# Routing cut in two passes, the steps behind attention in smaller pieces, and a third bank for the maxima

## The chip, the core and the metric

One core of a Trainium2 chip runs the whole program. The metric is the device time of one launch in microseconds. Engines are named as the profile names them: PE (TensorE, with PEld for its weight loads), DVE (VectorE), ACT (ScalarE), POOL (GpSimd), SP (SyncE, which here only issues transfers). PE's sums land in PSUM, which has eight banks of 128 x 512 f32.

## What is computed

Sixteen images of 256 channels and 512 positions go through three parts, one behind the other (shapes as in the reference, norms and reshapes cut):

```python
# 1: non-local convolution block
attn = softmax(einsum('bno,bom->bnm', theta, phi)); y = einsum('bnm,bmo->bno', attn, g)
x = bn(einsum('co,bno->bcn', w_w, y) + w_b) + x
# 2: t is (16, 512, 256); causal attention with 16 heads of 16
t = t + attn(ln(t)) @ w_out + b_out
# 3: experts choose their tokens
u = ln(t)
Sm = swapaxes(softmax(einsum('bsh,eh->bse', u, Wg)), 1, 2)     # (16, 8, 512)
G, I = top_k(Sm, 128)                                          # per image and expert
h1 = gelu(einsum('bekh,ehf->bekf', u[I], W1) + b1)
t = t.at[I].add(G * (einsum('bekf,efh->bekh', h1, W2) + b2))
```

The part called routing is `top_k`: for each of 16 x 8 = 128 rows (an image and an expert) the 128 largest of 512 gates, with their places.

## The kernel before

Four functions with a block of engine programs each run one after the other: `prepare_weights` and `project` (part 1 and the queries, keys and values, written to DRAM), `attend` (attention, and all that turns its result into gates), `route` (the top 128) and `run_experts`. Each engine runs its own instructions strictly in the written order; semaphores tie the engines together. A block ends when all its engines are through.

`attend` runs images b = 0 to 15. An image has eight steps j (a pair of heads each, `PAIRS`), a step has five fills f (`FILLS`); a fill is one bank of scores. The scores are computed twice. The first time (`find_max`, L906 on PE) they go to `s1_ps`, two banks, from where DVE takes the row maxima (L1076); `LEAD` = 5 steps ahead of use. Every other step closes a quad of heads: DVE turns the 32 columns of maxima (L1086), cuts them into a high and a low bf16 part (L1090, L1091), and SP writes both as extra rows into the stacked queries. The second time (`scores`, L922) the product thus comes with its maximum taken off, into two banks of `s2_ps`; ACT takes the exponential (L1054), POOL masks it (L1218). PE multiplies the probabilities by the values of the quad before (`values`, L936: one of four pieces beside fills (0,2), (0,4), (1,1) and (1,3) of a pair of steps), ACT copies the sum (L1043), PE turns it back (`turn_values`, L949), DVE divides by the sums (`normalise`, L1098 and L1100).

What follows attention for an image lies in the steps of later images, `back` on PE and ACT, `residual`, `norm` and `gates` on DVE. In two banks of `back_ps`: eight transposes of the attended tokens (L959, at the end of step 3 of the next image), one ACT copy of both banks (L1027), all eight matmuls by `w_out` in one row (L966, end of step 4; 16 records, since an f32 matmul leaves two), the sum with the input and its statistics on DVE (L1113 to L1123, beside step 5's fills), the deviation on POOL (L1200, L1201), the normalised tokens on DVE (L1134, step 6), eight transposes (L973), one ACT copy (L1030), the gate product (L980, step 7), and in the image after that the turned gates (L986) and their softmax on DVE (L1144 to L1155).

`route` is DVE alone between two transposes: sixteen rounds of MAX8, FIND_INDEX8 and MATCH_REPLACE8 over 128 x 512 (L1264 to L1266) take eight maxima each.

`run_experts` loops over 8 experts and, in each, 4 groups of 4 images. The first transfer of weights (`load(0)`) starts with the block. POOL gathers the chosen tokens two groups ahead (L1379), PE transposes them (`tokens`, L1417), DVE cuts them in two fp32r parts (L1544, L1547), PE multiplies by W1 (`first`, L1431), ACT writes the gelu twice (L1492), DVE forms the low part (`hidden`, L1571), PE multiplies by W2 (`second`, L1447), DVE adds bias and weights (`outputs`, L1592, L1595), POOL adds the rows into DRAM (L1391). PE's order in a group g is first(g+1), tokens(g+2), second(g); DVE's is hidden(g+1), tokens(g+2), outputs(g).

## Time and profile before

| What | us |
|---|---|
| three runs, median (lowest, highest) | 2073.59 (2071.01, 2080.71) |
| the profiled execution, own time | 2076.89 |
| its span | 2075.2 |
| setup and `project` | 0 to 470.7 |
| `attend`: maxima of the first five steps alone | 470.7 to 490.7 |
| `attend`: up to the last row maximum | 490.7 to 1175.4 |
| the rest of `attend` and `route` | 1175.4 to 1262.6 |
| `run_experts` | 1262.6 to 2075.2 |

Over the span PE is busy 90%, DVE 62%, ACT 48%, POOL 40%. Those shares are means over stages of different kinds, so the table is read by stage: in each, which engine is it that the others wait for.
### The profile page before, as it was taken

How to read it: one execution, taken by the hardware profiler on the slowest of the kernel's cores; microseconds unless marked ns; L12 is line 12 of the kernel's file. 1: busy time of each engine (PE TensorE's matmuls, PEld its weight loads, DVE VectorE, ACT ScalarE, POOL GpSimd, SP SyncE). 2: the span in 40 equal slices, each digit the busy share in tenths (PEclk: the TensorE clock that was granted, in tenths of full speed). 3: DMA queues.
4: the chain of work that ended last, by engine and by line, in shares of the span. 5: the costliest groups of instructions: out<-in, count | busy, mean ns of one | idle time of the engine just before them, and what ended most of it. 6: DMA issues, size and time to landing. Idle time of an engine off the chain costs nothing. (4 is left out here: it accounts for less than half of the span.)

```text
span 2075.2 us, 33837 instructions
## 1 busy us (share of the span) xinstructions
PE 1869.8 (90%) x12215; PEld 1299.7 (63%) x12215; DVE 1295.3 (62%) x4064; ACT 986.5 (48%) x1714; POOL 835.5 (40%) x1169
## 2 busy tenths in 40 slices
PE   6999999968999999999999933999999999999996
PEld 3667776652444444444444422888888898889985
DVE  3565666638878877888888656454555555555553
ACT  1455544433556555556556612454445544454430
POOL 2455555553333333333333302344445444444421
PEclk9999999977999999999999976999999999999997
DMA  2266666673454454445444213242333333332356
GB/s 67 92 214 216 215 212 209 203 263 104 113 146 133 122 136 122 133 113 144 133 124 132 74 41 112 33 90 42 84 67 71 65 62 69 67 89 42 46 159 213
DMA packets 181694, 247.40 MB, mean 119 GB/s; under 512 B 29197, under 2 KB 144406, under 8 KB 175383
## 3 DMA queue, kind: packets, MB, share of 16 engines
q1 hardware_dynamic: 155604, 210.74, 33.2%
q0 software_dynamic: 24576, 33.57, 9.9%
q8 instruction: 97, 1.59, 0.3%
q10 hardware_dynamic: 1348, 0.93, 0.1%
q14 instruction: 69, 0.57, 0.1%
HBM read 127.20 MB, written 117.44 MB: 118 GB/s over the span
## 5 line engine op out<-in xcount | busy, mean ns | idle before, releaser
L1076 DVE CUSTOM_DVE_ANT_0 sums_seen<-s_ps,future 128x512 bf16<-128x512 f32 (+3 forms) x1024 | 446.5, 485 | 113.6 <-PE s_ps L906 111.0
L1054 ACT ACTIVATE prob<-s_ps 128x512 f32<-128x512 f32 x640 | 363.0, 599 | 292.5 <-PE s_ps L922 287.8
L1218 POOL TENSOR_SCALAR_AFFINE_SELECT prob<-prob 128x256 f32<-128x256 f32 (+1 forms) x640 | 231.7, 363 | 452.8 <-ACT prob L1054 442.8
L1447 PE MATMUL out_ps<-w_part,h_part 128*128 128x256 f32 x3072 | 365.7, 280 | 10.9 <-DVE out_part L1592 10.9
L1431 PE MATMUL h_ps<-exT_part,w_part 128*128 128x512 f32 x1536 | 363.4, 396 | 7.0 <-DVE exT_part L1547 7.0
L1447 PEld LDWEIGHTS out_ps<-w_part,h_part 128*128 128x128 f32 x3072 | 358.1, 189 | 12.5 <-DVE out_part L1592 12.5
L1391 POOL DMA_INDIRECT acc<-out,rows x128 | 201.9, 1577 | 404.5 <-DVE out L1595 394.5
L1431 PEld LDWEIGHTS h_ps<-exT_part,w_part 128*128 128x128 f32 x1536 | 289.5, 190 | 69.8 <-DVE exT_part L1547 7.6
L1492 ACT ACTIVATE h_raw<-h_ps,b 128x512 f32<-128x512 f32 x256 | 176.3, 688 | 311.2 <-issue 202.2
L906 PE MATMUL s_ps<-k_stack,q_stack 96*128 96x512 bf16 (+3 forms) x1024 | 261.4, 318 | 61.4 <-DVE mx L1076 47.3
L1571 DVE TENSOR_TENSOR h_part<-h_raw,h_part 128x512 fp32r<-128x512 f32 x256 | 177.2, 692 | 197.7 <-ACT h_part L1492 197.7
L922 PE MATMUL s_ps<-q_stack,k_stack 98*128 98x512 bf16 (+3 forms) x1024 | 252.4, 309 | 5.9 <-ACT prob L1054 5.5
L906 PEld LDWEIGHTS s_ps<-k_stack,q_stack 96*128 96x128 bf16 x1024 | 75.3, 99 | 268.9 <-DVE mx L1076 223.2
L936 PE MATMUL o_ps<-prob,v 128*32 128x512 f32 (+3 forms) x2048 | 203.7, 472 | 0.0
L1379 POOL DMA_INDIRECT ex<-u_dram,rows x128 | 142.5, 1114 | 86.3 <-DVE b L1536 47.7
L1492 ACT ACTIVATE h_part<-h_ps,b 128x512 fp32r<-128x512 f32 x256 | 174.4, 681 | 0.0
L1592 DVE TENSOR_TENSOR out_part<-out_ps,b 128x256 f32<-128x256 f32 x128 | 54.0, 422 | 161.3 <-PE out_ps L1447 161.3
L922 PEld LDWEIGHTS s_ps<-q_stack,k_stack 98*128 98x128 bf16 x1024 | 92.7, 101 | 58.5 <-ACT prob L1054 16.7
L1503 ACT CAST w_part<-w_raw 128x1024 fp32r<-128x1024 f32 x32 | 31.9, 1048 | 120.6 <-PE out_ps L1447 73.9
L936 PEld LDWEIGHTS o_ps<-prob,v 128*32 128x32 f32 x2048 | 41.4, 110 | 71.1 <-issue 56.2
L1076 DVE DVE_READ_ACCUMULATOR2_ANT mx<- 128x1 f32 x1024 | 84.5, 83 | 0.0
L627 DVE SCALAR_TENSOR_TENSOR qk_rest<-side_ps,qk_b,qk_parts 128x512 f32<-128x512 f32 x64 | 48.1, 751 | 56.4 <-ACT qk_parts L544 56.4
(182 smaller groups left out, 2304.4 us busy)
## 6 DMA issues: line engine op xcount, KB each, us to landing
qk_dram<-qk_parts SPq DMA_DIRECT2D x64, 384.0 KB, 3.4
q_stack<-qk_dram SPq DMA_DIRECT2D x32, 768.0 KB, 6.3
k_stack<-qk_dram SPq DMA_DIRECT2D x32, 768.0 KB, 8.8
qk_dram<-qk_parts SPq DMA_DIRECT2D x64, 256.0 KB, 3.4
v_dram<-v_out SPq DMA_DIRECT2D x16, 1024.0 KB, 5.8
v<-v_dram SPq DMA_DIRECT2D x16, 1024.0 KB, 5.7
w_raw<-in_W SPq DMA_DIRECT2D x16, 1024.0 KB, 5.9
x_in<-in_x SPq DMA_DIRECT2D x16, 512.0 KB, 6.8
```

What stands on the lines that cost most here:

```text
L906: mm = pe.matmul(s1_ps[:, x, col:col + (t + 1) * P], qst[slot][0:SCORE_ROWS, h, t * P:(t + 1) * P], kst[slot][0:SCORE_ROWS, h, 0:(t + 1) * ...
L922: mm = pe.matmul(s2_ps[:, x, col:col + N - kb * P], kst[slot][:, h, kb * P:(kb + 1) * P], qst[slot][:, h, kb * P:N], start=True, stop=True)
L936: mm = pe.matmul(oT_ps[i * DV:(i + 1) * DV, kb * P:N], v[slot][:, kb, 4 * quad + i, :], prob[:, (2 * quad + g // FILLS) % SLOTS, g % FILLS ...
L1054: nc.scalar.activation(prob[:, j % SLOTS, f, :], s2_ps[:, (j * FILLS + f) % 2, :], ACT.Exp, scale=DK ** -0.5).then_inc(s.e_done, 1)
L1076: last = nc.vector.tensor_tensor_reduce(spare[2 * x + n][:, 0:size], s1_ps[:, x, col:col + size], keep.future[:, N - size:N], 1.0, MASKED, ...
L1218: nc.gpsimd.affine_select(out=block, in_=block, compare_op=ALU.is_ge, fill=0.0, base=0, pattern=[[0, len(cols)], [1, P]][2 - len(block.sha ...
L1379: pool.indirect_dma_start(out=ex[g % 2][:, i, :], out_offset=None, in_=keep.u2_dram[:, :], in_offset=bass.IndirectOffsetOnAxis(ap=rows[slo ...
L1391: pool.indirect_dma_start(out=keep.acc[:, :], out_offset=bass.IndirectOffsetOnAxis(ap=rows[slot][:, G * g + i:G * g + i + 1], axis=0), in_ ...
L1431: mm = pe.matmul(h_ps[:, f % H_BANKS, :], w1[a][:, k, f * P:(f + 1) * P], exT[g % 2][c][:, k, :], start=(k == 0 and i == 0), stop=(k == KC ...
L1447: mm = pe.matmul(out_ps[:, i % 2, 0:C], h1[g % 2][a][:, f, i * P:(i + 1) * P], w2[c][:, f, :], start=(f == 0 and j == 0), stop=(f == FB - ...
L1492: nc.scalar.activation(dst, h_ps[:, f % H_BANKS, :], ACT.Gelu_apprx_tanh, bias=b1[slot][:, f:f + 1]).then_inc(s.gelu_done, 1)
L1571: nc.vector.tensor_tensor(h1[g % 2][1][:, f, :], h1_raw[:, f % STAGES, :], h1[g % 2][0][:, f, :], ALU.subtract).then_inc(s.h_ready, 1)
```

## The change

Three things are done at once. In `attend`, `s1_ps` gets a third bank, for which `back_ps` gives up one of its two. What used two banks of `back_ps` at once now goes in halves through one: four transposes, an ACT copy, four transposes, an ACT copy; the product with `w_out` in four pieces of two matmuls; each at a named place (step, fill). The normalised tokens are formed by ACT (`norm`, with a shift that POOL works out), the two bf16 parts of the maxima by POOL (`split_max`); the normalised tokens, their transposes and the gates move by an image, to the steps 0 to 4 of the image after next. Routing is cut: rows of images 0 to 11 (96 of 128) are picked on DVE beside the steps 3 to 7 of the last image and behind it, the 32 rows of images 12 to 15 beside the first three groups of the first expert, whose fourth group (`LATE`) waits for them. The first expert's weights are loaded in step 3 of the last image. Some constants give up their memory at the end of `project` to make room.

```diff
+FIRST_IMAGES = 12
 def attend(nc, sems, keep, first, w):
+    S1_BANKS = 3
+    TURN_ATTENDED, READ_ATTENDED = ((3, 2), (3, 4)), ((3, 3), (4, 0))
+    BACK = ((4, 1), (4, 4), (5, 3), (6, 0))
+    RESIDUAL = ((5, 0), (6, 1), (5, 2), (5, 4), (6, 3), (7, 1), (7, 3))
+    NORM = ((0, 1), (0, 3), (1, 0), (1, 2))
+    TURN_NORMED, READ_NORMED = ((1, 3), (2, 0)), ((1, 4), (2, 1))
+    GATE_PRODUCT, READ_GATES, TURN_GATES, EXP_GATES = (2, 2), (2, 3), (3, 0), (3, 2)
+    GATES = ((3, 1), (3, 3), (3, 4), (4, 0))
+    PICKS = [(j, f) for j in range(3, 8) for f in (1, 4)][:9]
-        s1_ps = m.psum("s1_ps", [P, 2, 512])
+        s1_ps = m.psum("s1_ps", [P, S1_BANKS, 512])
-        back_ps = m.psum("back_ps", [P, 2, 512])
+        back_ps = m.psum("back_ps", [P, 512])
 @block.tensor
-                if past(b, 1) or j * FILLS + f >= 2:
-                    pe.wait_ge(s.max_done, n - 1)
+                if n >= S1_BANKS:
+                    pe.wait_ge(s.max_done, n - S1_BANKS + 1)
+            def turn_attended(b, slot, k):
+                if k == 0:
+                    pe.wait_ge(s.o_read, QUADS * (b + 1))
+                    if b >= 1:
+                        pe.wait_ge(s.gate_step, 4 * b - 2)
+                else:
+                    pe.wait_ge(s.aT_ready, KC * b + k)
+                for t in range(NB):
+                    mm = pe.transpose(back_ps[:, t * P:(t + 1) * P], attn[slot][:, t, k * P:(k + 1) * P], keep.ident[:, :])
+                mm.then_inc(s.aT_done, 1)
+            def project_back(b, t):
+                if t == 0:
+                    pe.wait_ge(s.aT_ready, KC * (b + 1))
+                if t == 2:
+                    pe.wait_ge(s.t2_ready, 2 * b + 1)
...
                     nc.scalar.activation(prob[:, j % SLOTS, f, :], s2_ps[:, (j * FILLS + f) % 2, :], ACT.Exp,
                                          scale=DK ** -0.5).then_inc(s.e_done, 1)
+                    if b >= 1 and (j, f) in READ_ATTENDED:
+                        read_turned(b - 1, READ_ATTENDED.index((j, f)))
+                    if b >= 2 and (j, f) in NORM:
+                        norm(b - 2, NORM.index((j, f)))
...
             def end():
                 normalise(B - 1, 1, QUADS - 2)
+                pick(9)
+                normalise(B - 1, 1, QUADS - 1)
+                pick(10)
...
             def inverse_deviation(b):
                 wait_apart(pool, s.mv2_ready, b + 1, keep.passed)
+                link = chain(pool, s.rstd2_step, 2, b)
+                nc.gpsimd.tensor_scalar(shift[:, :], mv[:, :, 0], -1.0, None, ALU.mult)
...
             def mask(b, j):
 
                 for f in range(FILLS):
+                    if (j, f) == (0, 0) and b >= 2:
+                        inverse_deviation(b - 2)
-def route(nc, sems, keep):
...
+def pick_eight(nc, keep, link, r, rows):
+    now, after = keep.left[r % 2][0:rows, :], keep.left[1 - r % 2][0:rows, :]
+    eight = slice(8 * r, 8 * r + 8)
+    link(nc.vector.max(keep.top[0:rows, eight], now))
+    nc.vector.max_index(keep.index[0:rows, eight], keep.top[0:rows, eight], now)
+    link(nc.vector.match_replace(after, keep.top[0:rows, eight], now, -1.0))
 def run_experts(nc, sems, keep, w, out_dram):
+    LATE = FIRST_IMAGES // G
             def group(e, slot, turn, g, left):
                 if left > 0:
                     first(*following(e, slot, turn, g))
+                if e == 0 and g == LATE - 2:
+                    pe.wait_ge(s.max_step, 2 * ROUNDS + 1)
+                    pe.wait_ge(s.out_step, G * (LATE - 2))
+                    turn_picked(pe, keep, REST, out_ps[:, 0, 0:REST], out_ps[:, 0, P:P + REST], s.routed_out)
+                    pe.wait_ge(s.rowT_ready, 2)
+            ROUNDS_AT = ((0, 1), (0, 4), (0, 7), (1, 1), (1, 3), (1, 5), (1, 7), (2, 0), (2, 2), (2, 4), (2, 6))
```

On PE, beside steps 3 and 4 of a middle image, before: `back_ps<-ident,attn` are the transposes of the attended tokens, `back_ps<-wout,attnT` their product with `w_out`.

```order
L922 MATMUL s_ps<-q_stack,k_stack 128x384
L922 MATMUL s_ps<-q_stack,k_stack 128x128
L959 MATMUL back_ps<-ident,attn 128x128 x8
L906 MATMUL s_ps<-k_stack,q_stack 128x256 x2
...
L936 MATMUL o_ps<-prob,v 32x256 x4
L949 MATMUL o_ps<-ident,oT 128x128 x4
L966 MATMUL back_ps<-wout,attnT 128x256 x8
L906 MATMUL s_ps<-k_stack,q_stack 128x512
```

And the same steps after the change:

```order
L990 MATMUL back_ps<-ident,attn 128x128 x4
L936 MATMUL s_ps<-k_stack,q_stack 128x384
L936 MATMUL s_ps<-k_stack,q_stack 128x128
L952 MATMUL s_ps<-q_stack,k_stack 128x384
L952 MATMUL s_ps<-q_stack,k_stack 128x128
L966 MATMUL o_ps<-prob,v 32x128 x4
L936 MATMUL s_ps<-k_stack,q_stack 128x256 x2
L952 MATMUL s_ps<-q_stack,k_stack 128x384
L952 MATMUL s_ps<-q_stack,k_stack 128x128
L990 MATMUL back_ps<-ident,attn 128x128 x4
...
L999 MATMUL back_ps<-wout,attnT 128x256 x2
```

The eight transposes stand as four and four with one fill between them, and the eight matmuls by `w_out` as two at a time.

On DVE, at the start of the first expert, before (`w_part` is the low part of the weights, `h_0_part` the low part of the hidden values of group 0):

```order
L1555 TENSOR_TENSOR w_part<-w_raw,w_part 128x1024 x4
L1544 CAST exT_part<-exT_ps 128x512 x2
L1547 TENSOR_TENSOR exT_part<-exT_ps,exT_part 128x512 x2
L1571 TENSOR_TENSOR h_0_part<-h_raw,h_0_part 128x512 x8
L1544 CAST exT_part<-exT_ps 128x512 x2
```

And after, from the second cut of the weights on:

```order
L1684 TENSOR_TENSOR w_part<-w_raw,w_part 128x1024 x2
L1363 MAX top_gates<-gates_left 32x8
L1364 MAX_INDEX top_index<-top_gates,gates_left 32x8
L1365 MATCH_REPLACE gates_left<-top_gates,gates_left 32x512
L1363 MAX top_gates<-gates_left 32x8
L1364 MAX_INDEX top_index<-top_gates,gates_left 32x8
L1365 MATCH_REPLACE gates_left<-top_gates,gates_left 32x512
L1673 CAST exT_part<-exT_ps 128x512 x2
L1676 TENSOR_TENSOR exT_part<-exT_ps,exT_part 128x512 x2
L1700 TENSOR_TENSOR h_0_part<-h_raw,h_0_part 128x512 x2
L1363 MAX top_gates<-gates_left 32x8
L1364 MAX_INDEX top_index<-top_gates,gates_left 32x8
```

Rounds of the second routing pass now stand ahead of the first tokens and between the pieces of the hidden values.

## Rows read from the trace of the kernel before

**Rows 1.** Windows by stage: us, each engine's busy us, granted clock, DMA share, GB/s

```profile
574.10:1165.60 591.50, 547.00 (x4178) 253.71 (x4174) 478.60 (x2174) 345.49 (x625) 204.41 (x547) 0.95 0.47 129
1175.40:1262.60 87.20, 35.24 (x275) 19.46 (x273) 49.56 (x135) 20.40 (x37) 11.85 (x30) 0.73 0.09 31
1262.60:1343.30 80.70, 64.11 (x368) 56.23 (x369) 37.13 (x66) 35.61 (x53) 28.33 (x23) 0.85 0.33 89
```

**Rows 2.** Windows of ten fills: image 0, then one of a later image

```profile
511.40:520.40 9.00, 8.81 (x73) 3.46 (x69) 7.94 (x38) 6.04 (x12) 3.63 (x11) 1.00 0.77 189
870.70:883.80 13.10, 11.07 (x78) 4.45 (x77) 11.84 (x51) 6.23 (x11) 4.89 (x12) 0.87 0.25 82
```

**Rows 3.** Timeline of PE in one image: start, us, instruction, idle before and releaser

```profile
854.28 1.07 PE L936 MATMUL o_ps<-prob,v 128*32 128x512 f32 x8
...
856.26 0.64 PE L936 MATMUL o_ps<-prob,v 128*32 128x256 f32 x8
856.83 0.66 PE L949 MATMUL o_ps<-ident,oT 128*128 128x128 f32 x4
857.33 0.38 PE L906 MATMUL s_ps<-k_stack,q_stack 96*128 96x512 bf16 x1
857.54 0.38 PE L922 MATMUL s_ps<-q_stack,k_stack 98*128 98x256 bf16 x2
...
867.23 3.62 PE L966 MATMUL back_ps<-wout,attnT 128*128 128x256 f32 x16
...
878.95 1.94 PE L936 MATMUL o_ps<-prob,v 128*32 128x512 f32 x8
```

**Rows 4.** Timeline of ACT in the same image

```profile
852.77 0.58 ACT L1043 COPY oT<-o_ps 128x512 f32<-128x512 f32 x1
853.24 1.75 ACT L1054 ACTIVATE prob<-s_ps 128x512 f32<-128x512 f32 x3
...
857.96 0.60 ACT L1054 ACTIVATE prob<-s_ps 128x512 f32<-128x512 f32 x1 [0.95 <-PE s_ps L922]
```

**Rows 5.** Timeline of DVE in the same image

```profile
855.71 0.56 DVE L1076 CUSTOM_DVE_ANT_0 sums_seen<-s_ps,future 128x384 bf16<-128x384 f32 x1 [0.81 <-PE s_ps L906]
...
857.46 0.18 DVE L1090 CAST mrow<-mxT 128x32 bf16<-128x32 f32 x1
857.67 0.19 DVE L1091 TENSOR_TENSOR mrow<-mxT,mrow 128x32 bf16<-128x32 f32 x1
857.78 0.25 DVE L1098 RECIPROCAL rden<-o_ps 128x16 f32<-128x16 f32 x1
```

**Rows 6.** Groups of ACT by line, in `project`: count, busy us, mean ns

```profile
L524 ACT ACTIVATE ln_u<-x,ln_shift,ln_rstd 128x256 f32<-128x256 f32 x48 | 24.9, 590 | 3.8 <-POOL ln_shift L704 3.8
```

**Rows 7.** Groups of POOL by line, in `attend`

```profile
L1201 POOL TENSOR_TENSOR ln_rstd<-ln_rstd,minus_half 128x4 f32<-128x4 f32 x14 | 14.6, 1039 | 1.2
```

**Rows 8.** Timeline of DVE in `route`: starts of the first two rounds

```profile
1225.94 0.69 DVE L1264 MAX8 top_gates<-gates_left 128x8 f32<-128x512 f32 x1
...
1228.12 0.69 DVE L1264 MAX8 top_gates<-gates_left 128x8 f32<-128x512 f32 x1
```

**Rows 9.** Timeline of DVE at the start of the experts

```profile
1268.75 2.36 DVE L1555 TENSOR_TENSOR w_part<-w_raw,w_part 128x1024 fp32r<-128x1024 f32 x2 [5.57 <-ACT w_part L1503]
...
1275.04 1.28 DVE L1544 CAST exT_part<-exT_ps 128x512 fp32r<-128x512 f32 x2
...
1288.83 0.69 DVE L1571 TENSOR_TENSOR h_part<-h_raw,h_part 128x512 fp32r<-128x512 f32 x1 [0.68 <-ACT h_part L1492]
```

**Rows 10.** Timeline of PE at the start of the experts

```profile
1296.09 12.85 PE L1431 MATMUL h_ps<-exT_part,w_part 128*128 128x512 f32 x48 [3.60 <-DVE exT_part L1547]
...
1343.31 11.15 PE L1431 MATMUL h_ps<-exT_part,w_part 128*128 128x512 f32 x48
```

**Rows 11.** Timeline of POOL at the start of the experts

```profile
1265.03 0.97 POOL L1379 DMA_INDIRECT ex<-u_dram,rows  x1 [0.30 <-issue]
...
1268.81 1.99 POOL L1379 DMA_INDIRECT ex<-u_dram,rows  x1 [0.30 <-issue]
```

## What the change is predicted to do

> **What bounds the kernel now.** I read the windows by stage first, then windows of ten fills, then the timelines of PE, ACT and DVE in one image, and last the stretch from the last row maximum to the fourth group of the first expert. The experts are left aside beyond that group: PE is busy there without gaps, and the change touches nothing of it.
>
> In thirteen images of attention an image takes 591.5 / 13 = 45.5 us, with PE busy 92%, DVE 81% and ACT 58% [rows 1]. None of them is full, so two of them wait for each other. A plain pair of steps shows how: 9.0 us, of which DVE works 7.94 [rows 2]. PE needs less: its starts are 0.22 us apart for the two products of a fill, 0.57 for a 256-column values piece, 0.5 for the turn, about 1.0 for the 512-column piece [rows 3]; with 0.8 and 0.4 for the two pieces between, ten fills cost 4.4 + 2.7 + 0.5 = 7.6. DVE then stands once per pair for 0.81 [rows 5]: with two banks it has at most two fills of 0.65 in hand while PE makes the 512-column piece. So a plain pair is DVE's 7.94 plus one gap of 0.8 to 0.9. The two other pairs of an image are worse: all matmuls by w_out stand in one row of 3.6 [rows 3], DVE runs dry and must catch up, PE then waits for it, and the granted clock falls: 0.87 in that pair, with a values piece at 1.94 in place of 1.07 [rows 2, 3].
>
> The second bound is the routing: from the last row maximum to the experts 87.2 us pass in which PE is busy 35 and DVE 50 [rows 1]. A round takes 1228.12 - 1225.94 = 2.18 [rows 8], sixteen of them 35.
>
> **Part 1: the images.** DVE loses the cast and the subtraction of the maxima, 857.78 - 857.46 = 0.32 per quad [rows 5], and the norm. With a third bank the 0.81 goes, as three fills of 0.65 cover PE's longest absence. A plain pair falls from 9.0 to about 8.0; PE's 7.6 is then late next. PE's work for an image is 4 x 7.6 plus the pieces behind attention: 3.5 for w_out, some 0.9 for each of two lots of transposes, 0.8 for the gates, so 36.5. That is the lower end for an image.
>
> What PE waits for in the new order decides the rest. Each half goes through the one bank as PE, ACT, PE, and the next PE piece stands one fill behind the first. From a score product to its exponential 857.96 - 857.54 = 0.42 pass [rows 3, 4], an exponential in a row costs 1.75 / 3 = 0.58, a 512-column copy 0.58 [rows 4]. So the copy is done 0.42 + 0.58 + 0.58 = 1.6 after the product started, and PE, with 0.22 for its product and 0.44 for one fill more, stands 0.9. That happens at (2,0) and (4,1). At (3,4) a values piece lies between, 0.5. At (3,2) PE waits for DVE to read the gates, 0.5; at (1,3) for the fourth norm, 0.4. Further, at (0,1) ACT waits for POOL: after the last mask POOL now does four small ones in a chain, of which the power alone is 1.04 [rows 7], 2.0 in all; ACT stands 0.8, adds a norm of 24.9 / 48 = 0.52 [rows 6], and PE's fifth product is 1.2 late. Steps 6 and 7 carry the residual sums on DVE and end 0.7 later than PE's work. With 0.2 of waiting left in each pair the sum is 36.5 + 3.2 + 1.2 + 0.7 + 0.8 = 42.4. The same way of counting gives 8.6 for the plain pair that takes 9.0, so I add 0.6: 43.0, or 2.5 less per image. For thirteen images that is 32; image 0 has four plain pairs, 4; image 1 and the first steps of image 15 together 4. **Sum: -40.** Bounds: 36.5 (all waits hidden) gives -125, and five hand-overs of 1.7 instead of 0.65 give +30 (below).
>
> Moved off DVE and put at nothing: the two halves of the maxima on POOL, which is busy 35% of an image [rows 1]; they are due two pairs later, and SP's eight row writes fit between. If that cover failed, the scores of the quad would wait.
>
> **Part 2: the last image and the first pass.** DVE carries this stretch. Of its 49.6 us [rows 1] the norms go (2.8) and some copies come, so 48 remain, and the question is how long it stands. Nine rounds, 20 us, lie beside steps 3 to 7, where no maxima are left to take. But the statistics of image 14 stand behind these rounds, at about 26 us into the stretch, and from there the chain is strict: POOL 2.0, four norms 2.1, two transposes with their copies 2.2, the copy and turn of the last quad 1.2; DVE has only round 9 for it and stands some 5.4. Then rounds 10 to 12, the two sums of image 15 with PE between them (3), three more rounds beside POOL and ACT, and behind them the gates of image 15, their transposes and a copy (5). 48 + 5.4 + 3 + 5 = 61 in place of 87.2. **Sum: -26**, with bounds -33 (no standing) and -18 (each wait half as long again and the clock at its lower level, as the mean of 0.73 in that stretch has it [rows 1]).
>
> **Part 3: the second pass beside the experts.** Weights come earlier, but the first transposed tokens do not: they hang on the gather. DVE now does four rounds and the cuts (8.7 + 4.7, and 0.7 for its small copies, 14.1) before the first cast, which stood 12.4 after the block's start [rows 1, 9]: +1.6. In hidden(0) DVE has 0.68 of idle per fill [rows 9], which covers a round per three fills, but the round behind the last fill is bare and stands ahead of the tokens for which PE already waits 3.60 [rows 10]: +2.2. In hidden(1) four rounds are 8.7 against 8 x 0.68 = 5.4: outputs(0) comes late and PE, with two banks, stands 3. In group 1 PE waits, after first(2), until the four rounds of hidden(2) are through, then for two transposes and two copies: 7.2. The gather of the late group starts only then and costs 1.2 more. **Sum: +15**, bounds +8 and +22.
>
> One rule speaks to the first gathers. A gather took 1.99 beside DVE's subtraction of the weights and 0.97 without [rows 9, 11]. The Trainium skill (SBUF — State Buffer, section "Who interferes with whom") says that a DVE instruction with two SBUF inputs contends with a GpSimd instruction that reads SBUF, and one with a single input outside the two-port modes does not; the row agrees for the first half, and no row here shows rounds beside a gather. By the rule the rounds cost the gathers nothing; if they did, four gathers by 1.0 each would put the tokens 1.7 later, and the sum at +17.
>
> **Sum.** -40 - 26 + 15 = -51 on the profiled 2076.9 gives 2026; that execution lies 3.3 above the median of the three runs, so 2022 on their scale.
>
> **Rivals.** *Full overlap.* PE's waits lie where it would wait for DVE anyway; an image takes 39.5, halfway to PE's own work: 13 x 6 + 8 = 86, with 11 from the routing 97, so 1977. For it: PE is 92% busy [rows 1] and the clock could stay at 1.00. Against: the hand-overs are in strict program order.
>
> *No gain in the images.* The third bank is paid back by the hand-overs, 45.5 as before. Routing alone gives -26 + 15 = -11: 2063, on the border of what can be told.
>
> *Slower: the hand-overs.* ACT lags by a further exponential or two at each of the five hand-overs, since the norms (2.1) have moved into its first pair. Each costs 1.7, an image 43.0 + 5 x 1.05 = 48.2: 13 x 2.7 = +35, less 4 and 11: 2093. It becomes slower than before once an image passes 45.5 + 15 / 13 = 46.7, so from 1.4 per hand-over. Against it: ACT is busy 58% [rows 1].
>
> *Slower: the clock.* The pair in which PE pauses has 0.87 [rows 2]. If the new small pauses kept a whole image there, 36.5 of PE work would be 42.0, +5.5 per image, 13 x 5.5 = 72 on my sum: 2094. The Trainium skill (TensorE: Matmul & The Clock Gate, "A second HAM failure mode: psum-queue depth-cycling") says that brief idling between groups of matmuls while a kernel goes round its PSUM banks makes the clock go down and up. The trace agrees only in part: plain pairs with small pauses show 1.00 [rows 2].
>
> *It does not do what it says.* The rounds beside the last image do not overlap, as DVE's waits there come in series: 25 more, 2047.
>
> **How the numbers follow.** Forecast 0.47 (2000 to 2050), full overlap 0.2, no gain 0.15 (half of it below the border), hand-overs 0.1, clock 0.04, no overlap of the rounds 0.04. What a measurement of this kernel can tell is about 0.5%, 10 us, so the border is 2063. Faster: 0.47 + 0.2 + 0.04 + 0.06 = 0.77; same 0.09; slower 0.14. The range reaches from inside the full overlap to past the border, 1965 to 2075, and leaves out the slow cases and the end of the fast one.
>
> **What would show it.** Right: images 42 to 44 us apart; PE's waits named after ACT's copies at the half turns, hardly any after the maxima; 55 to 65 us from the last row maximum to the experts; PE standing 5 to 9 us in group 1 of expert 0, and its fourth group starting some 96 us after the experts' start where it was 80.7 [rows 1, 10]. Wrong: images at 40 or at 46 and above, a clock below 0.95 over them, or PE waiting for the extra rows.

## The result and the profile after

| | before | predicted | after |
|---|---|---|---|
| median of four runs, us | 2072.48 | 2022 (1965 to 2075) | 2025.43 (2023.94 to 2030.19) |
| profiled execution, us: own time, span | 2076.89, 2075.2 | 2026 | 2030.19, 2028.4 |
| one image of attention | 45.5 | 43.0 | 42.71 |
| start to last row maximum | 1175.4 | -40 | 1134.5 (-40.9) |
| last row maximum to experts | 87.2 | 61 (-26) | 65.7 (-21.5) |
| experts to their fourth group | 80.7 | 96 (+15) | 99.1 (+18.4) |
| fourth group to the end | 731.9 | 731.9 | 729.1 (-2.8) |

The ratio is 0.977 (95% interval 0.975 to 0.979). The four differences add up to -46.8, and 2030.19 lies 46.7 below 2076.89. The last row is no effect of the change: over the twelve other kernels profiled below, whose code is the same there, the same stretch took 727.4 to 734.5.

The windows of the changed kernel that answer to [rows 1], then to [rows 2] (us, busy us of PE, PEld, DVE, ACT and POOL, granted clock, DMA share, GB/s); the first covers twelve images where [rows 1] has thirteen:

```profile
579.90:1092.40 512.50, 474.00 (x3855) 236.03 (x3854) 410.11 (x1861) 334.94 (x648) 213.27 (x625) 1.00 0.50 137
1134.50:1200.20 65.70, 41.65 (x280) 22.48 (x278) 47.05 (x132) 25.46 (x51) 13.24 (x36) 0.78 0.23 76
1200.20:1299.30 99.10, 70.83 (x370) 61.95 (x371) 69.00 (x147) 35.55 (x53) 27.32 (x23) 0.78 0.21 51
...
510.70:519.40 8.70, 8.30 (x72) 3.54 (x68) 7.52 (x36) 5.88 (x12) 4.03 (x13) 1.00 0.29 58
```

PE is busy 474.0 / 12 = 39.5 us per image, where it was 547.0 / 13 = 42.1. So 2.6 of the 2.8 us show as shorter busy time at the clock's higher level (1.00, 2.4 GHz, in place of 0.95), and PE's idle time per image hardly changed, 3.4 to 3.2. What it waits for did change. The waits of PE over 480 us of images, of the kernel before and then of the changed one (us, times, longest):

```profile
PE s_ps L906 <- DVE mx L1076: 33.3, 83, 0.8
PE s_ps L922 <- ACT prob L1054: 2.2, 10, 0.2
```

```profile
PE back_ps L999 <- ACT attnT L1092: 8.0, 11, 0.7
PE back_ps L1010 <- ACT ln_uT L1096: 8.0, 11, 0.7
PE s_ps L952 <- ACT prob L1130: 5.8, 12, 0.5
PE back_ps L1010 <- ACT ln_u L1111: 4.2, 11, 0.4
PE back_ps L990 <- DVE gate L1223: 3.9, 11, 0.4
PE s_ps L936 <- DVE mx L1171: 3.4, 12, 0.3
PE back_ps L990 <- ACT attnT L1092: 2.9, 11, 0.3
```

The waits for the maxima fall from 33.3 us to 3.4, one of 0.3 per image. In their place stand the five hand-overs of the one bank, once per image each: 0.7 + 0.7 + 0.4 + 0.4 + 0.3 = 2.5 us. No wait for the extra rows of the queries appears, so POOL's cutting of the maxima was covered. The scores' wait behind the first norm, 0.5 per image, has POOL's chain behind it; the timeline of ACT in one image:

```profile
1078.68 0.60 ACT L1111 ACTIVATE ln_u<-t,ln_shift,ln_rstd 128x256 f32<-128x256 f32 x1 [1.06 <-POOL ln_shift L1308]
```

In the last stretch DVE stands where the prediction put its waits, but longer. The timeline of DVE there:

```profile
1171.02 0.26 DVE L1189 RECIPROCAL rden<-o_ps 128x16 f32<-128x16 f32 x1 [7.53 <-PE o_ps L979]
...
1181.72 0.69 DVE L1205 TENSOR_TENSOR t<-back_ps,x1b_in 128x512 f32<-128x512 f32 x1 [2.62 <-issue]
1184.50 0.69 DVE L1205 TENSOR_TENSOR t<-back_ps,x1b_in 128x512 f32<-128x512 f32 x1 [2.08 <-PE back_ps L999]
...
1196.73 0.19 DVE L1222 TENSOR_REDUCE gate_max<-back_ps 128x4 f32<-128x32 f32 x1 [3.19 <-PE back_ps L1023]
...
1199.26 0.68 DVE L1288 COPY gates_left<-s_ps 32x512 f32<-32x512 f32 x1 [0.79 <-PE s_ps L1073]
```

The experts' start, on PE, against [rows 10]:

```profile
1216.38 14.17 PE L1533 MATMUL h_ps<-exT_part,w_part 128*128 128x512 f32 x48 [3.44 <-DVE exT_part L1676]
...
1237.19 13.88 PE L1533 MATMUL h_ps<-exT_part,w_part 128*128 128x512 f32 x48 [5.76 <-DVE exT_part L1676]
...
1266.88 11.15 PE L1533 MATMUL h_ps<-exT_part,w_part 128*128 128x512 f32 x48
1283.57 0.31 PE L1370 MATMUL out_ps<-ident,top_gates 32*128 32x32 f32 x1 [5.54 <-DVE top_index_f L1646]
...
1284.44 11.34 PE L1549 MATMUL out_ps<-w_part,h_part 128*128 128x256 f32 x72 [0.45 <-DVE rowT L1649]
1295.62 1.03 PE L1519 MATMUL exT_ps<-ident,ex 128*128 128x128 f32 x8
...
1299.32 11.17 PE L1533 MATMUL h_ps<-exT_part,w_part 128*128 128x512 f32 x48
```

From the experts' start (1200.2) the four groups begin at 16.2, 37.0, 66.7 and 99.1; before, at 15.0, 33.5, 58.0 and 80.7.

### The profile page after: what moved, and what is told of

Its sections match the earlier page's. It is cut to its first block and busy times, and to the rows that moved or that the text cites. A ratio compares the mean times of both kernels' runs of the same rounds, so it can differ in the third digit from the quotient of the medians.

```text
span 2028.4 us, 34094 instructions
## 1 busy us (share of the span) xinstructions
PE 1843.8 (91%) x12221; PEld 1309.3 (65%) x12221; DVE 1284.1 (63%) x3959; ACT 1010.1 (50%) x1810; POOL 867.7 (43%) x1329
## 5 line engine op out<-in xcount | busy, mean ns | idle before, releaser
L936 PE MATMUL s_ps<-k_stack,q_stack 96*128 96x512 bf16 (+3 forms) x1024 | 252.9, 309 | 17.7 <-PEq L298 10.0
L952 PE MATMUL s_ps<-q_stack,k_stack 98*128 98x512 bf16 (+3 forms) x1024 | 245.2, 301 | 8.8 <-ACT prob L1130 8.6
L966 PE MATMUL o_ps<-prob,v 128*32 128x512 f32 (+3 forms) x2048 | 191.8, 447 | 0.0
L936 PEld LDWEIGHTS s_ps<-k_stack,q_stack 96*128 96x128 bf16 x1024 | 82.3, 98 | 148.3 <-DVE mx L1171 94.5
L999 PE MATMUL back_ps<-wout,attnT 128*128 128x256 f32 x256 | 72.0, 406 | 12.6 <-ACT attnT L1092 11.8
```

What stands on the lines that cost most here:

```text
L936: mm = pe.matmul(s1_ps[:, n % S1_BANKS, col:col + (t + 1) * P], qst[slot][0:SCORE_ROWS, h, t * P:(t + 1) * P], kst[slot][0:SCORE_ROWS, h, ...
L952: mm = pe.matmul(s2_ps[:, x, col:col + N - kb * P], kst[slot][:, h, kb * P:(kb + 1) * P], qst[slot][:, h, kb * P:N], start=True, stop=True)
L966: mm = pe.matmul(oT_ps[i * DV:(i + 1) * DV, kb * P:N], v[slot][:, kb, 4 * quad + i, :], prob[:, (2 * quad + g // FILLS) % SLOTS, g % FILLS ...
```

## The experiments

All ratios are to the kernel before, all diffs to the changed kernel. An image is the distance of two turns of the gates on PE, read in the profiled execution, as are all stretches and waits.

**What the images' gain is made of.** Three runs take the parts of it away again.

```diff
+    USED_BANKS = 2
-                if n >= S1_BANKS:
-                    pe.wait_ge(s.max_done, n - S1_BANKS + 1)
+                if n >= USED_BANKS:
+                    pe.wait_ge(s.max_done, n - USED_BANKS + 1)
...
-                bank = fill_of(b, j, f) % S1_BANKS
+                bank = fill_of(b, j, f) % USED_BANKS
```

> The changed kernel with the maxima going round two banks in place of three; all else as changed. Theory A (the third bank carries the images): DVE stands 0.8 again in each of the four pairs of steps whenever PE makes its longest values piece, and PE waits for the maxima again (68 us of such waits now, 219 before). An image takes 44.5 to 45.5 us in place of 42.7, the whole 2025 + 14 x 2.3 = 2057. Theory B (what counts is that the matmuls by w_out and the transposes no longer stand in one row, and that DVE has less work): an image stays under 43.3, the whole under 2034.

Measured: 2046.2 us, ratio 0.986 (0.983 to 0.988); an image 43.95, clock 1.00, PE's waits for maxima 11.2 us in 480 where they were 3.4. Between the two theories: the third bank is worth 1.25 us an image, half of what A asked.

```diff
                 nc.vector.transpose(mxT[:, :], mx[quad % 2][:, :]).then_inc(s.max_turned, 1)
+                wait_apart(dve, s.max_turned, unit + 1, keep.passed)
...
+                nc.vector.tensor_copy(high, mxT[:, :]).then_inc(s.mrow_step, 1)
+                wait_apart(dve, s.mrow_step, unit + 1, keep.passed)
+                nc.vector.tensor_tensor(low, mxT[:, :], high, ALU.subtract).then_inc(s.mrow_ready, 1)
...
+                    if b >= 2 and (j, f) in NORM:
+                        norm(b - 2, NORM.index((j, f)))
```

> The changed kernel with the cast and subtraction of the maxima (0.32 us a quad) and the four norms (1.4 us an image) back on DVE, in the slots where ACT had the norms; three banks kept. That gives DVE 2.7 us more in an image, 36.9 of 42.7. Theory A (DVE is not full any more, and with three banks PE seldom waits for it): 0 to 1 us per image, 2025 to 2040. Theory B (DVE's work goes one to one into the image): 2.7 us per image, 2063.

Measured: 2042.3, ratio 0.984 (0.982 to 0.987); ten images of 43.4 and two of 44.9. So 0.7 us in most images and 0.9 on average for 2.7 us of DVE work. That is theory A, though the whole lies 2 us above its 2040: most of the moved work had found room in DVE's pauses.

With both edits at once only the small steps are left of the change to the images.

```diff
+    USED_BANKS = 2
...
+                nc.vector.tensor_copy(high, mxT[:, :]).then_inc(s.mrow_step, 1)
...
+                        norm(b - 2, NORM.index((j, f)))
```

> The changed kernel with both the third bank and the moved work undone (maxima round two banks, cast, subtraction and norm back on DVE): of the changes to the images only the small steps behind attention are left. Theory A (the parts add: two banks alone cost 1.25 us an image, the moved work alone 0.7): an image takes 44.6 us, the whole 2025 + 27 = 2052. Theory B (the two stand in for each other: with one of them gone the other still covers PE's long pieces, with both gone nothing does): 45.5 or more, as in the kernel before, the whole 2065 or above.

Measured: 2062.4, ratio 0.993 (0.991 to 0.995); an image 44.98. The image is nearer to theory A's 44.6 than to 45.5, the whole 10 us above A's 2052. The window over the images, and PE's longest wait there:

```profile
600.00:1080.00 480.00, 429.21 (x3440) 205.72 (x3438) 394.86 (x1790) 285.28 (x536) 172.89 (x473) 1.00 0.48 131
```

```profile
PE s_ps L937 <- DVE mx L1156: 26.2, 65, 0.6
```

The small steps alone bring the clock to 1.00 and yet only 0.5 us per image, since PE then waits for the maxima at the higher clock. From 45.0 the moved work gives 1.0 (two banks, 43.95), the third bank 1.3 (43.6 on average), both 2.3: they add, within 0.1.

**What a hand-over costs.** One run makes four hand-overs longer, one fills the longer waits with useless work, one takes the waits away.

```diff
-    TURN_ATTENDED, READ_ATTENDED = ((3, 2), (3, 4)), ((3, 3), (4, 0))
+    TURN_ATTENDED, READ_ATTENDED = ((3, 2), (3, 4)), ((3, 4), (4, 1))
-    TURN_NORMED, READ_NORMED = ((1, 3), (2, 0)), ((1, 4), (2, 1))
+    TURN_NORMED, READ_NORMED = ((1, 3), (2, 0)), ((2, 0), (2, 2))
```

> The changed kernel with four of ACT's copies out of the one bank behind attention each put one exponential later, while PE's pieces stay where they are: each half's turn, copy, turn takes 0.6 us more in which the bank is handed over. Theory A (PE stands at every hand-over, and each us of it goes into the image, which is where the 0.7 + 0.7 + 0.4 + 0.4 + 0.3 of waiting per image comes from): 4 x 0.6 = 2.4 us per image, 45.1 in place of 42.7, the whole 2025 + 34 = 2059. Theory B (PE would wait for maxima or scores a little later anyway, so the wait only moves): under 0.6 us per image, under 2034.

Measured: 2101.3, ratio 1.012 (1.010 to 1.015), 1.2% slower than the kernel before and neither theory; images of 46.7 to 48.5, 47.8 on average. That is 5.1 us more where A counted 2.4. PE's three longest waits over 480 us, and three windows of one image:

```profile
PE back_ps L1010 <- ACT ln_uT L1096: 17.1, 10, 1.7
PE back_ps L999 <- ACT attnT L1092: 12.2, 10, 1.2
PE back_ps L990 <- ACT attnT L1092: 11.6, 10, 1.2
```

```profile
670.00:680.00 10.00, 8.39 (x67) 3.74 (x67) 5.11 (x24) 5.63 (x12) 3.02 (x9) 0.83 0.37 111
680.00:690.00 10.00, 7.27 (x47) 4.10 (x47) 5.41 (x26) 4.59 (x10) 1.98 (x6) 0.82 0.48 116
690.00:700.00 10.00, 10.00 (x70) 4.84 (x63) 6.14 (x28) 3.83 (x8) 3.02 (x9) 0.84 0.19 44
```

All waits at hand-overs sum to 4.9 us per image, against 2.4 in the changed kernel over the same stretch. That is 2.5 of the 5.1, as A said; the rest goes with the granted clock, 0.94 over the images, partly at its lower level behind the late hand-overs. To tell whether that is the cause, the next run adds to these late reads:

```diff
+            def stay_busy(count):
+                for _ in range(count):
+                    pe.transpose(oq_ps[:, 0:P], keep.ident[:, :], keep.ident[:, :])
...
+                    if b >= 1 and (j, f) == TURN_ATTENDED[1]:
+                        stay_busy(9)
+                    if b >= 1 and (j, f) == BACK[0]:
+                        stay_busy(9)
+                    if b >= 2 and (j, f) == TURN_NORMED[1]:
+                        pe.wait_ge(s.o_read, QUADS * (b - 1) + 3)
+                        stay_busy(13)
```

> The kernel with four reads one exponential later, and in the three waits that grew longest by it (1.7, 1.2 and 1.2 us) PE now makes 13, 9 and 9 transposes of the identity, read by nobody, into a bank that is free there; the true pieces come no sooner. Theory A (of the 5.0 to 5.5 us that the late reads cost per image, 2.3 are the longer waits and the rest is the granted clock, 0.94 over these images, which falls after the waits): the clock over the images is 1.00 again, an image takes 45.1 us in place of 47.8, the whole 2025 + 33 = 2058. Theory B (the late copies hold up scores or maxima too, whatever the clock): 47.5 or more, the whole above 2090.

Measured: 2067.1, ratio 0.996 (0.995 to 0.998); every image 45.5, the clock 1.00:

```profile
600.00:1080.00 480.00, 454.27 (x3725) 242.36 (x3723) 360.96 (x1642) 296.78 (x573) 189.18 (x554) 1.00 0.48 130
```

Thirty-one transposes per image whose results nobody reads make the kernel with late reads 34 us faster. Theory A, with 0.4 us per image and 9 us in the whole more than it said: of the 5.1 us, 2.3 are the clock and 2.8 the waits with what fills them.

```diff
-    TURN_ATTENDED, READ_ATTENDED = ((3, 2), (3, 4)), ((3, 3), (4, 0))
-    BACK = ((4, 1), (4, 4), (5, 3), (6, 0))
-    RESIDUAL = ((5, 0), (6, 1), (5, 2), (5, 4), (6, 3), (7, 1), (7, 3))
-    NORM = ((0, 1), (0, 3), (1, 0), (1, 2))
+    TURN_ATTENDED, READ_ATTENDED = ((4, 1), (4, 4)), ((4, 2), (5, 0))
+    BACK = ((5, 2), (5, 4), (6, 3), (7, 0))
+    RESIDUAL = ((6, 0), (7, 1), (6, 2), (6, 4), (7, 2), (7, 3), (7, 4))
+    NORM = ((0, 2), (0, 4), (1, 0), (1, 2))
...
+    TURN_NORMED, READ_NORMED = ((1, 4), (2, 2)), ((2, 0), (2, 3))
+    GATE_PRODUCT, READ_GATES, TURN_GATES, EXP_GATES = (3, 0), (3, 1), (3, 3), (4, 0)
+    GATES = ((3, 4), (4, 1), (4, 2), (4, 3))
```

> The changed kernel with PE's pieces behind attention set two or three fills behind the piece whose ACT copy (or DVE reading) they wait for, in place of one or two; the norms one fill later, behind POOL's chain. No work is added or removed. Theory A (the waits at the hand-overs, 2.5 us an image, are paid in full): they fall under 0.5 and an image takes 40.5 us in place of 42.7, the whole 2025 - 30 = 1995. Theory B (PE is short of maxima or scores behind these waits, so that what is freed there is lost to DVE a little later): an image stays at 42 or above, the whole above 2013.

Measured: 1990.1, ratio 0.960 (0.958 to 0.962); an image 39.92. The window over images, and all that PE waits for in it:

```profile
600.00:1060.00 460.00, 453.90 (x3713) 222.64 (x3712) 394.28 (x1788) 324.93 (x628) 206.39 (x602) 1.00 0.53 148
```

```profile
PE s_ps L936 <- DVE mx L1171: 2.9, 11, 0.3
PE s_ps L952 <- ACT prob L1130: 2.4, 12, 0.2
```

No hand-over is waited for any more and PE is busy 98.7%. The waits, 2.5 at the hand-overs and the scores' 0.5, were paid nearly in full, 2.8 us per image; nothing behind them took them back.

**What the two-pass routing is worth.** One run keeps the changed attention, takes the rounds out of it and puts the routing of the kernel before, in one pass, between attention and the experts. The first expert's weights, too, are loaded only at the experts' start again, as in the kernel before.

```diff
-                    if not more and (j, f) in PICKS:
-                        pick(PICKS.index((j, f)))
...
+        route(nc, sems, keep)
         run_experts(nc, sems, keep, w, out)
```

> The changed attention alone: three banks, small steps, norm on ACT, maxima split on POOL; the routing in one pass between attention and the experts as in the kernel before. Theory A (the two parts add, and the two-pass routing gives 21.5 ahead of the experts and takes back 18.4 inside them): about 3 more than the changed kernel, 2028, the images at 42.7 us, 85 to 88 us from the last row maximum to the experts, the first expert's fourth group 81 after their start. Theory B (the first rounds hide behind waits that the new order of the last image makes longer anyway): without the rounds the stretch to the experts is shorter than 80 and the whole falls below 2022, so that the two-pass routing costs time.

Measured: 2039.8, ratio 0.983 (0.981 to 0.986). The last row maximum comes at 1130.8, and its stretch to the experts falls into the rest of attention and the routing:

```profile
1130.80:1187.30 56.50, 37.20 (x271) 20.07 (x270) 12.60 (x48) 25.35 (x51) 13.25 (x36) 0.85 0.16 51
1187.30:1225.80 38.50, 1.73 (x6) 0.93 (x6) 35.16 (x84) 0.00 (x0) 0.00 (x0) 0.50 0.00 0
```

Together 95, where the kernel before had 87.2: neither theory. The new order carries more of image 14's work beyond the last row maximum. So the two passes, with the early load of the weights, save 95 - 65.7 = 29 ahead of the experts and take back 14 to 19 inside them, where the fourth group starts at 79.9 in this run; the whole shows 14. No run takes back the early load alone. The rounds were not free in attention either: without them the last gates are read 56 us after the last row maximum, with them 63.5 (1134.5 to 1198.0).

```diff
-    PICKS = [(j, f) for j in range(3, 8) for f in (1, 4)][:9]
+    PICKS = [(j, f) for j in range(3, 8) for f in (1, 4)][:7]
...
-                pick(9)
+                for r in (7, 8, 9):
+                    pick(r)
```

> The changed kernel with two of the nine rounds of the last image's steps 3 to 7 moved behind its steps, to the one round there in whose neighbourhood DVE stood 7.5 us. Theory A (the statistics of image 14 come late because they queue behind these rounds, and the chain from them is strict): they come 4.4 us sooner, DVE's standing shrinks by as much, and 61.5 us pass from the last row maximum to the experts in place of 65.7, the whole 2021. Theory B (PE and ACT set this stretch, DVE's rounds ride along): 65 again, the whole 2025.

Measured: 2025.1, ratio 0.976 (0.973 to 0.978), which doesn't tell it from the changed kernel; the stretch does, 62.3 us in place of 65.7. Theory A with four fifths of its size: the rounds were queued ahead of image 14's statistics.

**What the second pass costs.**

```diff
-            ROUNDS_AT = ((0, 1), (0, 4), (0, 7), (1, 1), (1, 3), (1, 5), (1, 7), (2, 0), (2, 2), (2, 4), (2, 6))
+            ROUNDS_AT = ()
...
             expert(0, 0)
-            pick()
             cut_w1(0)
-            pick()
             cut_w2(0)
-            for _ in range(2):
-                pick()
```

> The changed kernel without the sixteen rounds of the second pass: the last four images take the tokens that the first pass left in the same rows, so that the output is not the reference's there; the transposes, the copies and the late gather stay. Theory A (the rounds are what PE stands for in the first groups): the fourth group starts 82 us after the experts' start (80.7 in the kernel before, 94 to 99 in the runs of the changed one so far), the whole 2025 - 14 = 2011. Theory B (the late gather and the slower clock of the start set it): 90 or later, the whole above 2018.

Measured: 2018.5, ratio 0.973 (0.970 to 0.975); the groups at 17.4, 35.4, 59.8 and 87.3. Between the theories: the rounds cost 12 of the 18.4, the rest stays without them. The 12 are against the profiled run of the changed kernel, whose fourth group starts at 99.1; in seven other profiled runs with the same code there it starts at 94.3 to 98.9, so 7 to 12. One part of the rest is new: the first group is later although four rounds ahead of it are gone. The first gathers on POOL in this kernel, then DVE's four subtractions for the cuts of the weights, about 1.2 us each:

```profile
1197.88 1.24 POOL L1481 DMA_INDIRECT ex<-u_dram,rows  x1 [12.15 <-DVE b L1665]
1199.42 1.89 POOL L1481 DMA_INDIRECT ex<-u_dram,rows  x1 [0.30 <-issue]
1201.61 1.94 POOL L1481 DMA_INDIRECT ex<-u_dram,rows  x1 [0.30 <-issue]
```

```profile
1198.10 4.63 DVE L1684 TENSOR_TENSOR w_part<-w_raw,w_part 128x1024 fp32r<-128x1024 f32 x4 [0.53 <-ACT w_part L1612]
```

and the same in the changed kernel, with rounds ahead of and between the cuts:

```profile
1201.09 1.24 POOL L1481 DMA_INDIRECT ex<-u_dram,rows  x1 [12.15 <-DVE b L1665]
1202.63 0.97 POOL L1481 DMA_INDIRECT ex<-u_dram,rows  x1 [0.30 <-issue]
1203.91 0.98 POOL L1481 DMA_INDIRECT ex<-u_dram,rows  x1 [0.30 <-issue]
...
1207.69 1.61 POOL L1481 DMA_INDIRECT ex<-u_dram,rows  x1 [0.30 <-issue]
```

```profile
1202.84 2.36 DVE L1684 TENSOR_TENSOR w_part<-w_raw,w_part 128x1024 fp32r<-128x1024 f32 x2
...
1207.26 2.36 DVE L1684 TENSOR_TENSOR w_part<-w_raw,w_part 128x1024 fp32r<-128x1024 f32 x2
```

The gathers beside rounds alone take 0.95. Those beside a cut are not all longer: it goes by when they start. The 1.89, the 1.94 and the 1.61 start inside a subtraction. The 0.97 and the 0.98 run beside the first cut too, but the one starts 0.21 ahead of its first subtraction, the other 0.07 ahead of its second (1203.98). So the rounds moved the cuts to where two more gathers start just ahead of a subtraction, which the prediction did not reckon with.

```diff
-            ROUNDS_AT = ((0, 1), (0, 4), (0, 7), (1, 1), (1, 3), (1, 5), (1, 7), (2, 0), (2, 2), (2, 4), (2, 6))
+            ROUNDS_AT = ((0, 2), (0, 5), (1, 2), (1, 5), (2, 2), (2, 5))
...
-                    if e == 0 and g == 0 and i == 1:
+                    if e == 0 and g == 0 and i < 3:
                         pick()
...
             tokens(0, 0, 1, 0)
+            for _ in range(2):
+                pick()
             hidden(0, 0, 1, 0)
             tokens(0, 0, 1, 1)
+            for _ in range(2):
+                pick()
```

> The changed kernel with the second pass's sixteen rounds set elsewhere: three ahead of the first cast in place of four, two each behind the cuts of the first and second group's tokens (where DVE stood 5.6 and 4.3 us), two in each group of hidden parts in place of three, four and four, three between the outputs of the first group in place of one. Theory A (a round costs only where it stands ahead of work that PE waits for): the fourth group starts 86 to 88 us after the experts' start, the whole 2025 - 9 = 2016. Theory B (PE's loss there is the clock, whatever the rounds' places): no change, 94 or later.

Measured: 2020.8, ratio 0.974 (0.972 to 0.977); the groups at 15.3, 33.7, 59.5 and 89.1. Theory A, 1 us later than it said: the same sixteen rounds, 10 us less in this stretch than in the profiled run of the changed kernel and 5 less than in the earliest of the others with its code; in the medians of the whole it is 4.6.

```diff
                 if e == 0 and g == LATE - 2:
+                    pe.wait_ge(s.exT_ready, KC * LATE)
+                    for _ in range(40):
+                        pe.transpose(exT_ps[:, 0, 0:P], keep.ident[:, :], keep.ident[:, :])
                     pe.wait_ge(s.max_step, 2 * ROUNDS + 1)
```

> The changed kernel with forty transposes of the identity, read by nobody, on PE where it stands 5.5 us in group 1 of the first expert for the second pass's last rounds; they go to a bank that is free there. Theory A (after the stand the granted clock is at its lower level, 0.50 for 5.6 us, and that, not the late gather, is why the group's second product takes 14.9 us with its transposes in place of 11.8): it takes 12 us, the clock over it is 0.95 or more, and the fourth group starts 2.5 to 3 us earlier, some 96 us after the experts' start beside 99. Theory B (the late gather holds it): 14.9 as before.

Measured: the whole 2027.0, ratio 0.975 (0.974 to 0.977), not to be told from the changed kernel; the second product of group 1 takes 1295.23 - 1283.34 = 11.9 us, the fourth group starts at 96.0. The windows of that product in the changed kernel (its start, then all of it), then in this one:

```profile
1284.40:1290.00 5.60, 5.56 (x26) 5.56 (x27) 0.27 (x3) 0.00 (x0) 3.90 (x4) 0.50 0.25 70
...
1284.40:1299.30 14.90, 14.86 (x104) 14.86 (x105) 5.06 (x12) 0.00 (x0) 8.66 (x7) 0.79 0.31 55
```

```profile
1283.30:1295.20 11.90, 11.87 (x104) 11.86 (x104) 5.31 (x12) 0.00 (x0) 8.67 (x7) 1.00 0.39 69
```

The size differs from run to run. In the profiled execution of the run with the moved work back on DVE, whose code and whose stand of 5.5 us are the same here, the first 5.6 us of that product have

```profile
1290.40:1296.00 5.60, 5.55 (x36) 5.55 (x37) 1.13 (x4) 0.00 (x0) 3.90 (x4) 0.72 0.23 70
```

and the product takes 13.4. Over the changed kernel and seven others with its code there the product takes 13.3 to 14.9. So theory A holds for the product: 1.4 to 3.0 us of the second pass were the clock after PE's stand, and the late gather cost nothing. The start of the fourth group doesn't show it by itself, since 96.0 lies among the 94.3 to 99.1 of the unfilled kernels.

**All three edits that gained**, in one kernel: the spread pieces, the rounds in DVE's gaps, two rounds later in the last image, each as in its diff above; of the three this much tells the kernel:

```diff
+    BACK = ((5, 2), (5, 4), (6, 3), (7, 0))
...
+    PICKS = [(j, f) for j in range(3, 8) for f in (1, 4)][:7]
...
+            ROUNDS_AT = ((0, 2), (0, 5), (1, 2), (1, 5), (2, 2), (2, 5))
```

> Three edits that each gave time by themselves, in one kernel: PE's pieces behind attention spread out, the second pass's rounds in DVE's gaps, two rounds of the first pass moved behind the last image's steps. Theory A (they lie in three stretches and add): 1990 - 5 - 3 = 1982; an image 39.9 us, 62 us from the last row maximum to the experts, the fourth group 89 us after their start. Theory B (the spread steps come later into the last image, and what the moved rounds gave there is lost again): 1986 or above, 65 us to the experts.

Measured: 1977.9, ratio 0.952 (0.951 to 0.954), the fastest kernel of the study, 47.6 below the changed one. An image 39.92, 63.3 us to the experts, the fourth group 87.8 after their start. The edits add, with 4 us more than theory A's sum; the rounds' later place keeps 2.5 of its 3.4.

## Where the prediction was right and where not

**Images.** The sum was right, -40 against -40.9 (-43 to -45 in five other profiled runs with the same images), and so was the mechanism at the hand-overs: PE's waits are now named after ACT's copies at the half turns, and the five hand-overs were put at 0.9, 0.9, 0.5, 0.5 and 0.4 where 0.7, 0.7, 0.3, 0.4 and 0.4 stand. PE's stand in group 1 of the first expert, 5.5 us, lies in the 5 to 9 that were named. The way to the 43.0 was not right in several of its terms, and they cancelled, so that the closeness of the sum is in part luck. The step "A plain pair falls from 9.0 to about 8.0" missed: it takes 8.7. The third bank removed DVE's limit, and ACT became the next one. The timelines of ACT and of PE in such a pair of the changed kernel:

```profile
515.42 0.58 ACT L1121 COPY oT<-o_ps 128x512 f32<-128x512 f32 x1
515.89 1.70 ACT L1130 ACTIVATE prob<-s_ps 128x512 f32<-128x512 f32 x3
```

```profile
516.56 0.39 PE L952 MATMUL s_ps<-q_stack,k_stack 98*128 98x384 bf16 x2 [0.37 <-ACT prob L1130]
```

ACT's copy of oT stands between the exponentials, and PE, with two banks of scores, waits for the one in line. By PE's starts in this pair, 0.7 us of the 8.7 are lost ahead of two score products, and the 8.0 that are left are PE's own work, which the prediction had put at 7.6: a product ahead of a values piece takes 0.31 and not 0.22. The prediction looked for what is late next on PE alone. The other term is PE's work in an image: 36.5 in the sum, 39.5 by busy time, and the run with spread pieces, 39.92 us an image with 0.5 of waits, bears out the 39.5. On the other side stood 3.2 for the hand-overs, which came as 2.5, 1.2 for the chain on POOL, which came as 0.5, 0.7 for the residual sums and 0.8 of waits in pairs, of which 0.3 is seen at the maxima, and 0.6 of allowance. Measured, the terms are 39.5 + 2.5 + 0.5 + 0.3 = 42.8.

The clock was only a rival in the prediction; in fact it was part of the gain. With the matmuls by w_out in one row the images had 0.95, with the small steps 1.00, before any other edit (44.98 us and 1.00 in the run with the small steps alone).

**The rivals.** The hand-overs at 1.7 us, an image of 48.2 and 2093 for the whole: the run with late reads is this case, at 47.8 and 2101. The price came out near by luck: the rival counted 5.2 us more of waits per image, where the run had 2.5 more (longest 1.2 to 1.7, not 1.7 each) and the rest by the clock. The clock at 0.87 in every image did not come: with waits of 0.3 to 0.7 it stayed at 1.00. The Trainium skill (TensorE: Matmul & The Clock Gate, "A second HAM failure mode: psum-queue depth-cycling") says that short idling between groups of matmuls, while they go round PSUM banks, makes the clock go down and up and costs throughput. The runs agree for the longer waits (0.82 to 0.84 in the three windows above) and not for the changed kernel's shorter ones. Full overlap, 39.5 an image, was given 0.2; it was not what the change did, but one further edit of the tables reached 39.92. The argument against it, strict program order at the hand-overs, holds only for the places that the change chose. That the images would gain nothing is refuted by 42.71 against 45.5, and that the rounds beside the last image would not overlap by the 29 us that the run with one pass takes longer there.

**The last image.** -26 was predicted, -21.5 measured, inside the bounds (-33 to -18). The steps that failed are the sizes of DVE's standing: 5.4 ahead of the last quad is 7.5, and 3 between the sums of image 15 is 4.7 (2.62 + 2.08). The 5 behind them came out as 3.19 + 0.36 + 0.79 = 4.3. In the run with two rounds later the 7.5 falls to 2.0 (1.74 + 0.28) while the 4.7 grows to 6.5 (2.70 + 3.84), and the stretch is 3.4 shorter. Left out was that the new order brings image 14's work later: with the routing in one pass behind it the stretch takes 95 us, 8 more than before.

**The second pass.** +15 predicted, +18.4 in the profiled run, 13.6 to 18.2 in seven others with the same code there (fourth group at 94.3 to 98.9). By steps, in the profiled run: the first group 1.6, measured 1.2; the round behind the last fill 2.2, measured 2.3; outputs(0) late 3, measured 5.2, of which 1 is the slower clock of the group ahead of it; group 1 with the late gather 7.2 + 1.2, measured 9.7. The step "The late gather of the late group ... costs 1.2 more" failed in its mechanism: the transposes of its tokens wait for nothing, and the filled wait shows the clock instead, 1.4 to 3.0 us. That the rounds would cost the gathers nothing held: 0.95 beside rounds alone. The Trainium skill (SBUF — State Buffer, "Who interferes with whom") says that a DVE instruction with two SBUF inputs contends with a GpSimd instruction that reads SBUF, and one with a single input, outside the two-port modes, does not. The runs agree with the second half, 0.95 beside the rounds, and with the first only for gathers that start inside a subtraction, 1.6 to 2.0 with over half a us of it to go; two that start just ahead of one took 0.97 and 0.98.

## What to carry to other kernels

When the limit between two engines is lifted, ask which buffer of the next pair is full, not only whose work is longer: here the maxima's banks gave way to the scores' banks and to the one bank behind attention. A hand-over that ends in a wait can cost nearly the whole wait where PE is near full (92% busy here, 2.8 of 3.0 us paid), and the waits here vanished by setting PE's next piece two or three fills behind. Where a wait of PE must stay, price the clock behind it as well; a run with useless transposes in the wait tells the two apart.

## What the runs showed of the hardware

- The granted clock over the images was 1.00 with waits of PE of 0.7, 0.7, 0.4, 0.4 and 0.3 us per image, 0.94 with 1.7, 1.2, 1.2, 0.4 and 0.4, and 1.00 again when the three longest were filled with 31 transposes. The filled kernel was 34 us faster. The longest wait alone does not tell, though: in the kernel before, waits of 0.32, 0.82, 0.66 and 0.21 us within 4 us (874 to 878) were followed by 2 us at 0.50.
- A stand of PE of 5.5 us was followed by 5.6 us at 0.50 in the changed kernel and at a mean of 0.68 to 0.74 in six others with the same code there; with 40 transposes in the stand the clock was 1.00 behind it.
- A gather on POOL takes 0.95 us beside rounds of maxima. One that starts inside a DVE subtraction with both inputs in SBUF took 1.20 to 1.99 us, the longer the more of the subtraction was left; one that starts 0.07 or 0.21 us ahead of a subtraction took 0.98 or 0.97.
